# Attention and mixture of experts on one core: the experts' loop written out, and the two layers' products interleaved

**Profile.** The page is one execution under the profiler, slowest core; times in us unless marked ns, Lnnn a source line. Parts: engine busy times, 40 slices in busy tenths (PEclk is TensorE's granted clock), DMA queues, the critical chain, the costliest instruction groups (busy, mean ns, idle before and its releaser), DMA issues.

```text
span 246.9 us, 7350 instructions
## 1 busy us (share of the span) xinstructions
PE 189.4 (77%) x2159; PEld 148.9 (60%) x2160; DVE 164.2 (66%) x706; ACT 122.2 (49%) x401; POOL 123.5 (50%) x190
## 2 busy tenths in 40 slices
PE   7476988888987899868798979898989999850000
PEld 2355777676766778554345869787868779640000
DVE  3379899999997769766675535464545655410993
ACT  2245666676664456333304646455545646411851
POOL 4457566565877643757730334344344435360490
PEclk9759999999999569995589999999999999996555
DMA  5674999763324100110112112212121212105423
GB/s 155 191 236 185 362 356 361 293 244 129 88 77 139 35 12 24 45 33 21 58 35 64 44 44 67 65 53 75 45 64 43 75 53 64 45 33 193 158 60 110
DMA packets 21034, 27.37 MB, mean 111 GB/s; under 512 B 2848, under 2 KB 16416, under 8 KB 19984
## 3 DMA queue, kind: packets, MB, share of 16 engines
q1 hardware_dynamic: 18448, 22.23, 27.6%
q0 software_dynamic: 2272, 4.67, 5.7%
q10 hardware_dynamic: 288, 0.14, 0.4%
HBM read 12.40 MB, written 14.63 MB: 109 GB/s over the span
## 4 chain that ended last, share of the span: by engine, by line
PE 48%; DVE 32%; DMA 7%; issue 6%; POOL 4%; ACT 1%; SPq 1%; DVEq 0%; POOLq 0%; ACTq 0%
PE psQ L1156 6%; PE psG L1156 6%; DVE nmax L486 5%; PE psM L1156 5%; PE psG L1143 5%; DVE qbd L500 5%; DVE att L464 5%; PE psG L738 4%; PE psV L682 4%; PE psG L1145 3%; PE psG L1144 3%; DMA ctx<-ctxT 3%; POOL slot_rows L366 2%; PE psA L1130 2%; DVE x_res L1052 2%
## 5 line engine op out<-in xcount | busy, mean ns | idle before, releaser
L911 POOL DMA_INDIRECT y_rows<-y,dst x39 | 37.3, 957 | 58.8 <-DVE y L1012 54.3
L1099 ACT ACTIVATE h<-psG,b_now 128x128 f32<-128x128 f32 x156 | 44.6, 369 | 41.6 <-PE psG L1145 36.1
L366 POOL DMA_INDIRECT slot_rows<-xrow,pos x32 | 31.9, 997 | 8.5 <-issue 8.2
L682 PE MATMUL psV<-vbd,pT_all 128*128 128x136 f32 (+3 forms) x256 | 35.9, 294 | 0.0
L682 PEld LDWEIGHTS psV<-vbd,pT_all 128*128 128x128 f32 x256 | 33.7, 203 | 1.0
L1143 PE MATMUL psG<-xg_hi,w_hi 128*128 128x128 f16 x156 | 30.9, 222 | 0.2 <-issue 0.2
L1145 PE MATMUL psG<-xg_hi,w_lo 128*128 128x128 f16 x156 | 30.5, 219 | 0.0
L1144 PE MATMUL psG<-xg_lo,w_hi 128*128 128x128 f16 x156 | 30.5, 219 | 0.0
L486 DVE TENSOR_REDUCE nmax<-psG 128x16 f16<-128x1024 f32 x16 | 19.6, 1225 | 4.6 <-PE psG L622 4.1
L570 ACT ACTIVATE pT_all<-psG 128x1024 f32<-128x1024 f32 x16 | 16.4, 1024 | 9.0 <-PE psG L644 9.0
L500 DVE TENSOR_SCALAR qbd<-q_parts,cst 128x256 f16<-128x256 f16 x64 | 17.9, 374 | 0.6
(11 more groups left out here) (153 smaller groups left out, 444.0 us busy)
## 6 DMA issues: line engine op xcount, KB each, us to landing
slot_rows<-blank SPq DMA_DIRECT2D x8, 1032.0 KB, 5.9
w_raw<-w_ffn SPq DMA_DIRECT2D x16, 256.0 KB, 3.3
xg_row<-slot_rows SPq DMA_DIRECT2D x39, 64.5 KB, 1.8
w_raw<-y_rows SPq DMA_DIRECT2D x4, 512.0 KB, 5.5
x_sb<-x_rows SPq DMA_DIRECT2D x4, 256.0 KB, 3.4
ctx<-ctxT SPq DMA_DIRECT2D x16, 64.0 KB, 2.8
row_sb<-rows SPq DMA_DIRECT2D x1, 827.5 KB, 6.2
out<-x SPq DMA_DIRECT2D x3, 256.0 KB, 2.3
```

What stands on the lines that cost most here:

```text
L366: g.indirect_dma_start(slot_rows, bass.IndirectOffsetOnAxis(pos[:, t, i:i + 1], 0), xrow[:, t, i, :], None).then_inc(rows_out, 16)
L682: last = t_.matmul(psV[:, P + 34 * hp:P + 34 * upto].rearrange("p (h b c) -> p b h c", b=2, c=17), pT[s2][:, hp // 2, P * (hp % 2):P * (hp ...
L911: g.indirect_dma_start(y_rows, bass.IndirectOffsetOnAxis(dst[u % GROUP][:], 0), y[u % 3][:], None).then_inc(y_out[u % 3], 16)
L1099: last = a.activation(h[r][:, P * c:P * c + P], psH[r][:, P * c:P * c + P], ACT.Gelu, bias=b1_now[r][:, c:c + 1])
```

**Starting point.**

| what | value |
|---|---|
| time, median of 3 runs | 247.1 us |
| the profiled execution: its own time, its span | 249.03 us, 246.9 us |
| PE busy | 189.4 us, 77% of the span |
| DVE busy | 164.2 us, 66% |
| ACT busy | 122.2 us, 49% |
| POOL busy | 123.5 us, 50% |
| mean granted TensorE clock | 0.885 |
| PE from 145.17 to 212.11 us, the five rounds | granted clock 1.00 |

**Reference program.**

```python
logits = flat @ router_w.T + router_b
topk_vals, topk_idx = jax.lax.top_k(logits, 2)
topk_w = jax.nn.softmax(topk_vals, axis=-1)
for e in range(8):
    cw = jnp.sum(jnp.where(topk_idx == e, topk_w, 0.0), axis=-1)
    y = jax.nn.gelu(flat @ w1[e].T + b1[e], approximate=False)   # 128 -> 512
    y = y @ w2[e].T + b2[e]                                      # 512 -> 128
    out = out + y * cw[:, None]
out = layernorm(out + hidden_states, ln_w, ln_b)
```

**Change tried.** All engines' steps are written out; there is no loop any more. TensorE and ScalarE load all five codes ahead of the first step, and VectorE loads one at a time in steps 4, 12, 20 and 28, with the first ahead of its additions on x1. TensorE has three products on zeros behind each of its loads, and 24 in place of 36 ahead of them. In each step TensorE does, chunk by chunk, three f16 products of the first layer of tile v-3 and then one f32 product of the second layer of tile v-5; the waits for GELU and for the output buffer stand ahead of the first chunk.

```diff
-GAP_FILL = 36
+GAP_FILL, CODE_FILL = 24, 3
...
+    CODE_AT = [min(k, CODES - 1) for k in range(0, SLOT_TILES, CODED)]
...
-    def steps(engine, step, end):
-
-        for v in range(FIRST):
-            step(v, v, 0)
-        with engine.Fori(0, (LAST - FIRST) // GROUP) as i:
-            for k in range(GROUP):
-                step(i * GROUP + (FIRST + k), FIRST + k, i)
-        for v in range(LAST, end):
-            step(v, v, 0)
+    def steps(step, end):
+
+        for v in range(end):
+            step(v)
...
+    def code_of(engine, k):
+        return engine.value_load(e_code[0:1, CODE_AT[k]:CODE_AT[k] + 1], min_val=0, max_val=E ** CODED - 1)
+
+    def expert_of(codes, t):
+        k = min(t // CODED, len(CODE_AT) - 1)
+        return (codes[k] >> (3 * (t - CODE_AT[k]))) & (E - 1)
...
     # vector
+        def step(v):
+            if v % CODED == 4 and len(expert_codes) < len(CODE_AT):
+                expert_codes.append(code_of(v_, len(expert_codes)))
...
     # scalar
+        expert_codes = [code_of(a, k) for k in range(len(CODE_AT))]
...
     # tensor
-            if asks(v0):
-                code[0] = coded(t_, v, v0)
+        expert_codes = []
+        for k in range(len(CODE_AT)):
+            expert_codes.append(code_of(t_, k))
+            for _ in range(CODE_FILL):
+                t_.matmul(psH[0], warm[:, 0:P], warm[:], start=True, stop=True)
...
-                if v0 >= 6:
-                    pe.wait_ge(gelu_ready, v - 5)
-                for c in range(FC):
-                    f = slice(P * c, P * c + P)
+            if runs(v, OUT_LAG):
+                ro = (v - OUT_LAG) % 3
+                expert_o = expert_of(expert_codes, v - OUT_LAG)
+                pe.wait_ge(gelu_ready, v - (OUT_LAG - 1))
+                if v >= OUT_LAG + 3:
+                    pe.wait_ge(y_ready, v - (OUT_LAG + 2))
+
+            for c in range(FC):
+                f = slice(P * c, P * c + P)
+                if runs(v, 3):
                     w1_hi = w_hi[:, bass.ds(expert, 1), f].rearrange("p a f -> p (a f)")
                     w1_lo = w_lo[:, bass.ds(expert, 1), f].rearrange("p a f -> p (a f)")
                     t_.matmul(psH[r][:, f], w1_hi, xg_hi[r][:], start=True, stop=False)
                     t_.matmul(psH[r][:, f], w1_hi, xg_lo[r][:], start=False, stop=False)
-                    last = t_.matmul(psH[r][:, f], w1_lo, xg_hi[r][:], start=False, stop=True)
-                last.then_inc(h_ps, 1)
-            if runs(v0, OUT_LAG):
...
-                for c in range(FC):
-                    f = slice(P * c, P * c + P)
-                    last = t_.matmul(psY[r][:, 0:D], h[r][:, f], w2[:, bass.ds(expert, 1), f].rearrange("p a f -> p (a f)"),
-                                     start=c == 0, stop=c == FC - 1)
-                last.then_inc(y_ps, 1)
+                    last_h = t_.matmul(psH[r][:, f], w1_lo, xg_hi[r][:], start=False, stop=True)
+                if runs(v, OUT_LAG):
+                    last_y = t_.matmul(psY[ro][:, 0:D], h[ro][:, f],
+                                       w2[:, bass.ds(expert_o, 1), f].rearrange("p a f -> p (a f)"),
+                                       start=c == 0, stop=c == FC - 1)
+            if runs(v, 3):
+                last_h.then_inc(h_ps, 1)
+            if runs(v, OUT_LAG):
+                last_y.then_inc(y_ps, 1)
```

More of the change, by code:

```diff
@@ L256, in xattn_moe_kernel @@
             psX=psA, psH=[psG[:, g] for g in range(3)], psY=[psG[:, 3], psQ, psM],
-            w2=w_raw[:, EXPERTS:2 * EXPERTS], w2_in=wraw_in,
+            w2=w_raw[:, EXPERTS:2 * EXPERTS], w2_in=wraw_in, warm=warm,
             y_back=w_raw[:, 0:EXPERTS].rearrange("p e f -> p (e f)").rearrange("p (t i d) -> p t i d", i=2, d=D),
@@ L742, in experts @@
 def experts(nc, stack, x1, top, w_hi, w_lo, row_sb, col_sb, b1_sb, slot_rows, rows_out, y_rows, out, totals, totals_ps, last_top,
-            psX, psH, psY, w2, w2_in, y_back, weighted, mixed, normed, scaled):
+            psX, psH, psY, warm, w2, w2_in, y_back, weighted, mixed, normed, scaled):
     GROUP = 6
@@ L827, in experts, with runs @@
     stored = sem("stored")
-    FIRST, LAST = 9, SLOT_TILES
-    def steps(engine, step, end):
-        for v in range(FIRST):
-            step(v, v, 0)
-        with engine.Fori(0, (LAST - FIRST) // GROUP) as i:
-            for k in range(GROUP):
-                step(i * GROUP + (FIRST + k), FIRST + k, i)
-        for v in range(LAST, end):
-            step(v, v, 0)
[L841 to L863, removed]
+    def steps(step, end):
+        for v in range(end):
+            step(v)
+    def runs(v, lag):
+        return 0 <= v - lag < SLOT_TILES
+    def code_of(engine, k):
[3 more added lines that the diff above has]
+        return (codes[k] >> (3 * (t - CODE_AT[k]))) & (E - 1)
     out_t = out.rearrange("(t p) d -> p t d", p=P)
@@ L977, in vector @@
         all_before()
+        dve.wait_ge(tab_ready, 1)
+        first_code = code_of(v_, 0)
         for k in range(BLOCKS):
@@ L980, in vector @@
                              ALU.add).then_inc(x1b_ready, 1)
-        dve.wait_ge(tab_ready, 1)
-        code = [0]
-        def step(v, v0, i):
-            if asks(v0):
-                code[0] = coded(v_, v, v0)
-            if runs(v0, 2):
-                r = (v0 - 2) % 3
+        expert_codes = [first_code]
+        def step(v):
+            if v % CODED == 4 and len(expert_codes) < len(CODE_AT):
+                expert_codes.append(code_of(v_, len(expert_codes)))
+            if runs(v, 2):
+                r = (v - 2) % 3
                 dve.wait_ge(xg_ps, v - 1)
@@ L994, in step @@
                 v_.tensor_tensor(xg_lo[r][:], psX[:, 0:P], xg_hi[r][:], ALU.subtract).then_inc(xg_ready, 1)
-            if runs(v0, 3):
-                xb = xg[(v0 - 3) % GROUP]
-                expert = expert_of(code[0], v0, 3)
+            if runs(v, 3):
+                xb = xg[(v - 3) % GROUP]
+                expert = expert_of(expert_codes, v - 3)
                 v_.tensor_tensor(xb, xb, b2_all.rearrange("p (e d) -> p e d", e=E)[:, bass.ds(expert, 1), :]
                                  .rearrange("p a d -> p (a d)"), ALU.add).then_inc(xb_ready, 1)
-                v_.tensor_tensor(dst[(v0 - 3) % GROUP][:], xg_row[(v0 - 3) % GROUP][:, D:ROW],
-                                 empty_row[:, bass.ds(v - 3, 1)], ALU.min).then_inc(dst_ready, 1)
-            if runs(v0, OUT_LAG):
-                r = (v0 - OUT_LAG) % 3
+                v_.tensor_tensor(dst[(v - 3) % GROUP][:], xg_row[(v - 3) % GROUP][:, D:ROW],
+                                 empty_row[:, v - 3:v - 2], ALU.min).then_inc(dst_ready, 1)
+            if runs(v, OUT_LAG):
+                r = (v - OUT_LAG) % 3
                 dve.wait_ge(xb_ready, v - (OUT_LAG - 1))
                 dve.wait_ge(y_ps, v - (OUT_LAG - 1))
-                if v0 >= OUT_LAG + 3:
-                    dve.wait_ge(y_out[r], uses(v0, OUT_LAG, i) * 16)
-                v_.tensor_tensor(y[r][:], psY[r][:, 0:D], xg[(v0 - OUT_LAG) % GROUP],
+                if v >= OUT_LAG + 3:
+                    dve.wait_ge(y_out[r], (v - OUT_LAG) // 3 * 16)
+                v_.tensor_tensor(y[r][:], psY[r][:, 0:D], xg[(v - OUT_LAG) % GROUP],
                                  ALU.add).then_inc(y_ready, 1)
-        steps(dve, step, SLOT_TILES + OUT_LAG)
+        steps(step, SLOT_TILES + OUT_LAG)
         def finish(k):
@@ L1081, in normalise, with step @@
             last.then_inc(normed_ready, 1)
[L1083 to L1088, removed]
+        def step(v):
+            if not runs(v, 3):
                 return
-            r = v0 % 3
-            expert = expert_of(code[0], v0, 3)
+            r = v % 3
+            expert = expert_of(expert_codes, v - 3)
             a.copy(b1_now[r][:], b1_sb[:, bass.ds(expert, 1), :].rearrange("p a c -> p (a c)")).then_inc(b1_ready, 1)
@@ L1094, in step @@
             act.wait_ge(h_ps, v - 2)
-            if v0 >= OUT_LAG + 1:
+            if v >= OUT_LAG + 1:
                 act.wait_ge(y_ps, v - 5)
@@ L1101, in step @@
             last.then_inc(gelu_ready, 1)
-        steps(act, step, SLOT_TILES + 3)
+        steps(step, SLOT_TILES + 3)
         for k in range(BLOCKS + 2):
@@ L1116, in tensor, with step @@
         pe.wait_ge(w2_in, 16 * PAIRS)
-        code = [0]
-        def step(v, v0, i):
-            if asks(v0):
-                code[0] = coded(t_, v, v0)
[L1123 to L1128, removed]
+        expert_codes = []
[3 more added lines that the diff above has]
+                t_.matmul(psH[0], warm[:, 0:P], warm[:], start=True, stop=True)
+        def step(v):
+            if runs(v, 2):
+                r = (v - 2) % GROUP
+                pe.wait_ge(xg_in[r], (v - 2) // GROUP * 16 + 16)
+                if v > 2:
                     pe.wait_ge(xg_ready, v - 2)
                 t_.transpose(psX[:, 0:P], xg[r], id32).then_inc(xg_ps, 1)
[L1131 to L1135, removed]
+            if runs(v, 3):
+                r = v % 3
```

(30 more changed lines are left out.)

**Effect.** New time over old: 0.9707, so faster.

The changed kernel takes 239.26 us (median of four runs, 239.05 to 242.04), the kernel before 247.24 us beside it; the ratio is 0.9707 with a 95% interval of 0.963 to 0.978. So 8.0 us were won, of 11.1 forecast.

A forecast was written before the change was run, and what follows sets the result against it. The prediction took TensorE to set the pace in the experts' stage: 247.1 us, less 12.0 for shorter steps without loop boundaries, plus 0.9 for fillers and code loads, gives 236.0 us, range 231.5 to 241.0.

The forecast's parts named there:

- TensorE sets the pace here, and the boundary is the waste in it: Experts' stage: waits run through TensorE; a step takes 1.92 us inside the loop body, 3.33 across a boundary, 2.23 on average.
- Written out, every step would take the 1.92 us of a step inside a round, 9.3 us less: Experts' stage, 30 steps: without branch and code load they take 57.6 us in place of 66.94, 9.3 less.
- With the interleaving the written-out steps would all be 1.83 us (12.0 us less): Experts' stage: interleaving takes 0.09 us off each step, so 30 steps take 54.9 us, 2.7 less again, 12.0 in all.
- The burst of f32 passes had 0.26 us to give: TensorE's eight f32 passes: 1.15 us in the loop, 0.89 in the drain; up to 0.26 a step open, 0.09 counted.
- The interleaving would fill gaps and shorten the step: TensorE's steps: short issue gaps between the two kinds of product may fill too; with the bursts, 0.09 us a step counted.
- The gathers leave room for the shorter step: Experts' stage: the pace of gathers and scatters allows a step of 1.83 us.
- Fillers and code loads would cost 0.9 us in front: Ahead of the tiles: three more filling products cost 0.6 us on the path, waits for five code loads 0.3.
- The strongest way to the other side, the sequencer as the limit in straight code at 2.37 us a step: Experts' stage: address computing per product limits straight code, 2.37 us a step, 252.2 us in all; slower had chance 0.04.

**Why the time fell by 8 us, and not by 11.**

The main cause of the gain is that the loop's boundaries are gone, the five places where TensorE branches and loads a code ahead of its next six steps. With the steps written out and the products left in bursts (all twelve f16 products, then the four f32 ones), the experts' stage (first transpose to read-back) fell from 92.94 to 86.39 us, and the kernel from 244.84 to 241.35 (ratio 0.981, 0.972 to 0.990); with both parts of the change the stage is 85.72 us. With the interleaving alone it was 92.69 us and the kernel's time did not move (ratio 1.003, 0.997 to 1.009). The difference between the two written-out kernels, 0.7 us of stage, comes from one execution each and their times' intervals overlap; that the interleaving gained anything is not shown.

Point by point, what the prediction had:

- **TensorE sets the pace here, and the boundary is the waste in it: right.** The forecast read 3.33 us across a boundary against 1.92 inside a round, and 2.23 as the mean. The 30 steps of the loop did fall, from 66.84 to 61.71 us.
- **Written out, every step would take the 1.92 us of a step inside a round, 9.3 us less: too much.** The loop's steps do take 9.2 us more than 30 of 1.92, but writing them out with the products in bursts gave back 4.1 us. Late gathers and register work, which the next point prices, took the place of the rest.
- **With the interleaving the written-out steps would all be 1.83 us (12.0 us less): this is the step that failed.** They are 2.06 on average, so 5.1 us came in place of 12.0. Three things stand in the 0.23 us between. Late gathers are the first: with eight gather buffers in place of six the 30 steps took 58.88 us, 2.8 less, 0.09 a step. Register work, by which the sequencer finds the address of each product, is the second: with eight buffers and with the weights at fixed addresses (which gives a wrong result and serves to measure) they took 56.57, another 2.3 us or 0.08 a step. The third is that the interleaved order itself needs 1.89 us of the array, 0.06 more than forecast.
- **The burst of f32 passes had 0.26 us to give: a misreading.** The prediction held 1.15 us in the loop against 0.89 in the drain. But in the chain 0.89 is the distance between the modelled ends of two bursts that follow one another, and 1.15 runs from a burst's own start to its modelled end. The timeline of the kernel before has the drain's bursts at 1.06, 0.90 apart, and one from the loop with the transpose behind it 0.99 after its start; the passes themselves stand 0.111 us apart in both:

```profile
180.44 1.15 PE L1156 MATMUL psM<-w_raw,h 128*128 x8
...
181.43 0.27 PE L1130 MATMUL psA<-col_sb,xg_row 128*128 128x128 f32 x1
...
217.45 1.06 PE L1156 MATMUL psQ<-w_raw,h 128*128 x8
218.35 1.06 PE L1156 MATMUL psM<-w_raw,h 128*128 x8
```

- **The interleaving would fill gaps and shorten the step: wrong on the array.** With the weights at fixed addresses, interleaved steps take 1.89 us and steps in bursts 1.73. An f16 product follows the last one after 0.055 us, an f32 pass after 0.111, and each change from f16 to f32 costs 0.053 us on top. The likely reason is the weight load of the first f32 pass: in the trace it starts with the last f16 product, which hides only half of it. The cost is measured, the reason is read from the pitches. The Trainium skill, "TensorE: Matmul & The Clock Gate", section "Weight-path perf modes — Fast Weight Load (FWL) and DoubleRow", says that the fast weight load is used for 128 weights of a type other than FP32; by the section "LDWEIGHTS (loading the stationary operand)" the load of 128 columns takes 128 / 1.2 = 107 ns. The f32 passes here, 0.111 us apart, are near that figure, and the f16 products, 0.055 apart with a new load each, agree with a faster load for f16. With addresses from registers the loss doesn't show, since the sequencer is then the slower of the two: in the loop both orders take 66.84 us, and coarser interleaving (pairs of chunks) took 61.57 against 61.71.
- **The gathers leave room for the shorter step: wrong, and not because the step is shorter.** A gather into one of six buffers is asked for only when the tile six earlier is out of VectorE, and about 3.3 us later TensorE wants it, in the even steps of the loop too. A gather that lands in 1.8 us has room. But in the changed kernel one landed after 2.56 and one after 3.68 us, and TensorE waited for them (0.18 and 0.78 us at 158.4 and 185.8 us); the step behind each was 2.28 and 2.29 us. All seven slow gathers behind the first six tiles (2.35 us or more) had a 16 KB packet of the instruction queue in flight beside them. The straight code brought seven such packets in the 30 steps, the loop one, and in the loop no gather from tile 9 on took over 1.92 us. So writing the loop out probably made the gathers late by itself; this stands on when they happen and was not tested.
- **Fillers and code loads would cost 0.9 us in front: they cost nothing.** The fillers ended at 124.38 + 3.40 = 127.78 us and TensorE then waited 0.69 us more for the first gather. So the gather and not the fillers ended last; the change leaves the scatters ahead of that gather alone.
- **Left out of the sum: 1.2 us ahead of the loop's first step (step 9) and 0.9 behind its last (step 38).** The step into the loop was 3.20 us with a late gather in it and is now 1.97. With the loop kept and the products interleaved it was 2.48 in its own execution, so part of the 1.2 may be chance.
- **The strongest way to the other side, the sequencer as the limit in straight code at 2.37 us a step: the mechanism exists, its size was wrong.** Straight code with addresses from registers takes 1.96 us a step once gathers are on time. The 2.37 us step behind the loop belonged to the recovery from a boundary: each of those between rounds shows it as steps of about 2.8, 2.6 and 2.2 us.

The parts add up: 5.1 + 1.2 + 0.9 = 7.2 us in the experts' stage, of 8.0 in the medians. The first transpose came 2.17 us earlier in the changed kernel's profiled execution, but the same mark moves by over 5 us between executions of kernels that differ ahead of it only in fillers and code loads, so it can't be counted as a gain.

What stays open: the written-out bursts with eight buffers and addresses from registers were not run, so it is not known which order is the better one there. Branch and code load were only taken out together, and for all engines at once; at a boundary TensorE's branch takes 0.21 us and its load 0.31 us, and no run tells their shares of the 1.7 to 1.9 us apart. And no run kept the instruction transfers away from the gathers.

**What to carry to other kernels.**

A loop boundary costs TensorE not one long step but three: count from the last even step to the next even one before pricing an unrolling. Don't count all of it as won: of 9.2 us the unrolling alone gave back 4.1. When a loop is written out, look at how long each transfer takes in the new trace, since gathers of 1.8 us came to take up to 3.7; two more gather buffers, a change of one number, brought 2.8 us here. Interleaving f16 and f32 products costs array time, and it won nothing here; to see what the limit is, fix the addresses once: steps of 1.96, 1.89 and 1.73 us separate register work, the changes of type and the rest.

**What the runs showed of the hardware.**

- Steps with fixed addresses differ by 0.01 us for 30 steps on end; with addresses from registers and the same eight buffers the same steps take 1.88 to 2.07 us. The irregular step was a sign of the sequencer, though the profile puts hardly any idle time down to "issue" there.
- Behind the long step at a loop boundary TensorE needs two more steps, of 2.6 and 2.2 us, until it keeps its pace again, and behind a late gather one of 2.3 to 2.4. The granted clock is 1.00 from 145.17 to 212.11 us of the kernel before and from 140.15 to 201.86 us of the changed one, so the clock has no part in it.
- f16 products of 128 columns with a new weight load each follow one another after 0.055 us (170.13, 170.19, 170.24).
- Straight code brought more transfers of instructions over the DMA engines: seven 16 KB packets of that queue in 30 steps against one in the loop. Every slow gather (2.35 to 3.68 us, the others about 1.8) had one beside it; one packet in each kernel slowed none.
